# Layer 0's second norm and its FFN in one block, with the norm's statistics made tile by tile inside the attention loop

### What does this kernel compute?

```python
def _layernorm(x, axis=-1, eps=1e-05):
    m = jnp.mean(x, axis=axis, keepdims=True)
    v = jnp.var(x, axis=axis, keepdims=True)
    return (x - m) / jnp.sqrt(v + eps)

def _act_fake_quant(x, clip_factor):            # inside _L0_ffn_ref
    scale = jax.nn.sigmoid(clip_factor) * jnp.max(jnp.abs(x)) / QMAX
    return jnp.clip(_ste_round(x / scale), -QMAX - 1.0, QMAX) * scale
...
x = x + jnp.tanh(g_xattn[0]) * _L0_xattn_ref(_layernorm(x, axis=-1), ctx_1024, ctx_1024, ...)
x = x + jnp.tanh(g_ffn[0]) * _L0_ffn_ref(_layernorm(x, axis=-1), clip_x, clip_down, w_gate, w_up, w_down)
...
```

### Which lines change?

The norm's separate block is gone; its parts stand at the head of the FFN's block. Its statistics are made in the attention's loop: one tile's bn_stats and bn_aggr at each odd step, one step after that tile's addition, and the last tile's behind the loop. On VectorE the maximum comes before the copy of the first turned half, and the copy after the maximum is handed to TensorE. ScalarE has its copy of the second half before the Sigmoid, without a separate table load for it. The quantising waits for both copies.

```diff
--- before.py
+++ after.py
@@ -316,14 +316,21 @@
             sp.wait_ge(k.stored, 16)
 
 
-def norm_vector_head(v, k, tiles):
+def norm_vector_tile(v, k, t, before):
+
+    v.bn_stats(k.ln_stats[:, t, :], k.x_all[:, t, :]).then_inc(k.ln["stats_done"], 1)
+    v.wait_ge(k.ln["stats_done"], before + t + 1)
+    v.bn_aggr(k.ln_mv[:, t, :], k.ln_stats[:, t, :]).then_inc(k.ln["var_ready"], 1)
+
+
+def norm_vector_head(v, k, tiles, measured=False):
 
     ln, n = k.ln, k.ln_tiles
     stats, moments, std, rstd = k.ln_stats[:, 0:tiles], k.ln_mv[:, 0:tiles], k.stat_all[:, 0, 0:tiles], k.stat_all[:, 1, 0:tiles]
-    for t in range(tiles):
+    for t in range(0 if measured else tiles):
         v.bn_stats(stats[:, t, :], k.x_all[:, t, :]).then_inc(ln["stats_done"], 1)
     v.wait_ge(ln["stats_done"], n + tiles)
-    for t in range(tiles):
+    for t in range(0 if measured else tiles):
         v.bn_aggr(moments[:, t, :], stats[:, t, :]).then_inc(ln["var_ready"], 1)
     v.wait_ge(ln["rooted"], k.ln_calls + 1)
     v.reciprocal(rstd, std).then_inc(ln["rstd_ready"], 1)
@@ -808,6 +815,11 @@
                 v.scalar_tensor_tensor(out=k.x_all[:, i, :], in0=ps[0:TP, Y_BANK, 0:D], scalar=k.gate[:, 0:1],
                                        in1=k.x_all[:, i, :], op0=ALU.mult, op1=ALU.add).then_inc(added, 1)
 
+            def measure(i):
+
+                v.wait_ge(added, i + 1)
+                norm_vector_tile(v, k, i, k.ln_tiles + TILES_ALL)
+
             for i in range(B_ALL + PROJECT_LAG):
                 if i < B_ALL:
                     shift(i)
@@ -819,6 +831,9 @@
                     extract(i - EXTRACT_LAG)
                 if i >= PROJECT_LAG and i % 2 == 0:
                     add((i - PROJECT_LAG - 1) // 2)
+                elif i > PROJECT_LAG:
+                    measure((i - PROJECT_LAG - 2) // 2)
+            measure(TILES_ALL - 1)
 
         @block.gpsimd
         def _(pool):
@@ -951,11 +966,12 @@
     names = ("max_turned", "max_row", "max_spread", "sig_done", "xq_done",
              "up_done", "silu_done", "hidden_done", "hidden_max", "hq_done", "down_done", "steps", "added")
     s = {n: k.sem("l0f_" + n) for n in names}
-    layer_norm(k, TILES_ALL, func=ACT.Sigmoid)
 
     with nc.Block() as block:
         @block.scalar
         def _(act):
+            norm_scalar_root(act, k, TILES_ALL)
+            norm_scalar_turned(act, k, TILES_ALL, 0)
             act.activation(sig[:], W0.clip, ACT.Sigmoid).then_inc(s["sig_done"], 1)
             warm(act, k, ACT.Silu)
             for c in range(NGC):
@@ -976,6 +992,7 @@
                 pe.matmul(ps[:, 3, 256 + i:257 + i], ones[0:1, :], row[:, i:i + 1],
                           start=True, stop=True).then_inc(s["max_spread"], 1)
 
+            norm_tensor(pe, k, TILES_ALL, 0)
             spread(0, TP)
             pe.wait_ge(s["xq_done"], 1)
             for c in range(NGC):
@@ -999,10 +1016,14 @@
         def _(v):
             do = Steps(v, s["steps"])
 
+            norm_vector_head(v, k, TILES_ALL, measured=True)
+            v.wait_ge(k.ln["xn_ready"], k.ln_tiles + TILES_ALL)
             do(v.tensor_reduce(amax[0:TP, 0:1], k.xn_all, XY, ALU.max, apply_absolute_value=True))
 
             def scale(i, rows):
                 v.sem_inc(s["max_row"], 1)
+                if i == 0:
+                    norm_vector_turned(v, k, TILES_ALL, 0)
                 v.wait_ge(s["max_turned"], i + 1)
                 v.tensor_reduce(row[:, i:i + 1], ps[0:1, 3, 128:128 + rows], X, ALU.max).then_inc(s["max_row"], 1)
                 v.wait_ge(s["max_spread"], i + 1)
@@ -1013,6 +1034,7 @@
 
             scale(0, TP)
             do(v.tensor_scalar(sg[:], wsc[0:GC, 0:8], asc[0:GC, 0:1], None, ALU.mult))
+            v.wait_ge(k.ln["moved"], k.ln_moves + 2)
             do(v.tensor_scalar(xq32[:], k.xnT[:], ainv[:, 0:1], ROUND, ALU.mult, ALU.add))
             do(v.tensor_scalar(xq32[:], xq32[:], ROUND, -QMAX - 1.0, ALU.subtract, ALU.max))
             v.tensor_scalar(xq[:], xq32[:], QMAX, None, ALU.min).then_inc(s["xq_done"], 1)
@@ -1042,6 +1064,7 @@
             do(v.tensor_tensor(k.tmp, own_banks(ps), dn_row.unsqueeze(1).to_broadcast([TP, TILES, D]), ALU.mult))
             v.scalar_tensor_tensor(out=k.x, in0=k.tmp, scalar=gh[:, 0:1], in1=k.x,
                                    op0=ALU.mult, op1=ALU.add).then_inc(s["added"], 1)
+    norm_counted(k, TILES_ALL)
 
 
 def query_projection(k, tag, w_loaded, w, qT, scale, bias=None, scratch=None):
```

### What did one profiled run look like?

One profiled execution on the slowest core, in us unless ns is written; L12 is line 12 of the kernel. 1 busy time (PEld: TensorE's weight loads), 2 busy tenths in 40 slices (PEclk: granted clock), 3 DMA queues, 4 the chain that ended last, 5 costly groups with the idle time before them and its releaser, 6 DMA issues. The chain is left out here.

```text
span 559.2 us, 10352 instructions; the slowest of 8 cores (549.3 to 559.2 us)
## 1 busy us (share of the span) xinstructions
PE 417.2 (75%) x3911; PEld 274.3 (49%) x3911; DVE 394.2 (71%) x906; ACT 280.2 (50%) x490; POOL 190.6 (34%) x211
## 2 busy tenths in 40 slices
PE   7999999994527777966565999953557788888824
PEld 3556765752213645755553777832344334454401
DVE  2574666976657896895687958643356899999954
ACT  3436334443324976753133789642526576546611
POOL 4318223620001523500050010000445799768810
PEclk9888867886555998995785799985758899999975
DMA  8503940197000077504997000009495997590000
GB/s 233 162 2 55 121 74 2 31 125 173 0 1 1 2 132 90 146 2 132 258 191 171 2 25 1 2 1 274 73 114 119 118 110 88 66 102 4 1 0 5
DMA packets 14398, 44.84 MB, mean 80 GB/s; under 512 B 2554, under 2 KB 2794, under 8 KB 14236
## 3 DMA queue, kind: packets, MB, share of 16 engines
q1 hardware_dynamic: 14348, 44.18, 44.6%
HBM read 25.10 MB, written 0.06 MB: 45 GB/s over the span
## 5 line engine op out<-in xcount | busy, mean ns | idle before, releaser
L2780 ACT ACTIVATE probs<-ps 125x896 f32<-125x896 f32 x48 | 43.9, 914 | 31.9 <-PE ps L2735 31.6
L2802 DVE TENSOR_REDUCE top<-ps 125x16 f32<-125x896 f32 x48 | 51.9, 1082 | 7.4 <-PE ps L2719 7.4
L2855 POOL TENSOR_TENSOR folded<-probs 125x448 f32<-125x448 f32 x48 | 54.4, 1134 | 7.5 <-ACT probs L2780 6.2
L2735 PE MATMUL ps<-own_head,minus_top_T 128*128 128x448 bf16 x96 | 27.1, 365 | 6.6 <-ACT minus_top_T L2772 6.6
L828 POOL TENSOR_TENSOR scores<-scores,inverse 128x448 f32<-128x448 f32 x16 | 15.7, 982 | 45.9 <-DVE inverse L793 45.9
L377 ACT ACT_TABLE_LOAD x17 | 21.8, 1283 | 18.3 <-PEq L1614 11.6
L1845 DVE CUSTOM_DVE_ANT_0 parts_region<-ps,l2a_fside,l2a_row_floor 112x1000 f32<-112x1000 f32 x16 | 20.1, 1259 | 14.2 <-PE ps L1651 14.0
L2719 PEld LDWEIGHTS ps<-q_blocks,k_rows 128*128 128x128 bf16 x384 | 24.0, 99 | 11.8 <-DMA k_rows<-k_parts 2.4
L710 ACT ACTIVATE scores<-scores 128x448 f32<-128x448 f32 x16 | 9.2, 577 | 40.8 <-DVE scores L783 40.8
L2814 DVE TENSOR_REDUCE sums<-folded 125x16 f32<-125x448 f32 x48 | 29.1, 607 | 0.3 <-POOL folded L2855 0.3
L2749 PE MATMUL ps<-probs,v_scaled 125*32 125x224 f32 x384 | 28.0, 367 | 1.2 <-POOL v_scaled L2865 1.2
(11 more groups left out here) (418 smaller groups left out, 1146.7 us busy)
## 6 DMA issues: line engine op xcount, KB each, us to landing
k_rows<-parts_region SPq DMA_DIRECT2D x48, 187.5 KB, 15.7
k_rows<-k_parts SPq DMA_DIRECT2D x48, 187.5 KB, 10.2
l2a_fside<-in_fside SPq DMA_DIRECT2D x5, 656.2 KB, 17.5
experts<-in_experts SPq DMA_DIRECT2D x8, 384.0 KB, 7.5
parts_region<-in_ctxT SPq DMA_DIRECT2D x4, 750.0 KB, 12.3
l2a_fside<-in_fside SPq DMA_DIRECT2D x1, 1968.8 KB, 11.6
k_rows<-in_pack_l1a SPq DMA_DIRECT2D x2, 752.0 KB, 16.2
ctx<-in_ctxT SPq DMA_DIRECT2D x2, 750.0 KB, 9.4
```

Source lines behind the costliest of these rows:

```text
L2735: ins = pe.matmul(heads(pair_of(m)[:, a, :]), minus_T[:, m % SLOTS_S].rearrange("p a n -> p (a n)"), own_head[:, a * HEADS // 2:(a + 1) * ...
L2780: act.activation(pr[:, m % RING, :].rearrange("p (a n) -> p a n", a=2), pair_of(m)[0:CH], ACT.Exp).then_inc(exped, 1)
L2802: v.tensor_reduce(top[:, m % FOLD_RING, :].rearrange("p (a h) -> p a h", a=2), pair_of(m)[0:CH].rearrange("p a (h q) -> p a h q", q=S), X, ...
L2855: pool.tensor_tensor(folded[:, m % FOLD_RING, :].rearrange("p (h q) -> p h q", h=HEADS), z[:, :, 0:S // 2], z[:, :, S // 2:S], ALU.add).th ...
```

### What were the times without the change?

| what | value |
|---|---|
| median of three runs | 554.91 us |
| the profiled execution's own time | 560.95 us |
| its span (core 1, the slowest) | 559.2 us; all cores 549.3 to 559.2 |
| mean granted TensorE clock of that core | 0.807 |
| busy over the span: PE, DVE, ACT, POOL | 417.2, 394.2, 280.2, 190.6 us |
| ACT_TABLE_LOAD | 17 times, mean 1283 ns |

### What was predicted before the run?

TensorE was taken to pace the loop, and a single chain, mostly VectorE's, to bound what follows. Statistics 1.8 plus seam 2.5 minus loop 0.7 gave 3.6 us: 554.9 - 3.6 = 551.3 us, range 547.5 to 555.0.

### What happened to the run time?

New time over old: 0.9879, so faster.

| | kernel before | changed kernel | ratio, 95% interval |
|---|---|---|---|
| first measurement, medians of four | 555.75 us | 548.45 us (546.42 to 552.42) | 0.9879, 0.9834 to 0.9924 |
| again, both on one chip | 564.02 us | 559.35 us | 0.9917, 0.9887 to 0.9946 |
| again, both on another chip | 564.56 us | 559.35 us | 0.9937, 0.9895 to 0.9978 |
| from the last addition of the loop to the first scale, starts on VectorE, first profiles | 11.9 us | 7.4 us | |

The changed kernel is faster by 0.6 to 1.2%. The profiled execution after took 549.1 us with a span of 547.3 (core 5); before it was 560.95 and 559.2. The first is one of the four timed runs of its kernel. The second is none of them: the four of the kernel before took 552.49 to 558.46, all less than 560.95.

A forecast was written before the change was run, and what follows sets the result against it.

The forecast's parts named there:

- The likeliest case: Whole kernel: the time changes by no more than 1%, chance 0.79.
- Statistics behind the last addition: VectorE after the loop: only the last tile's statistics stay behind the last addition, 1.8 us saved.
- The seam between norm and FFN: Between normalising and first scale: in one block the maximum starts at once, 2.9 us saved, net 2.5 us.
- 0.2 us for the copy: VectorE behind the maximum: copying the turned half, 0.6 us, partly fills 0.50 us left idle, costing some 0.2 us.
- a late Sigmoid: ScalarE before the first scale: Sigmoid and table load stand behind the other half's copy, at most 0.3 us more lost.
- The step that was off: Attention's loop: seven tiles' statistics add 3.6 us of VectorE work against 15.1 us of uneven waits; 0.7 us lost.
- no later stage waits for anything of fixed time: After the changed stretch: nothing later absorbs the gain, so the 3.6 us should reach the kernel's end.

The follow-up runs named there:

- two variants of the changed kernel: Changed kernel with the copy before the maximum, one run of 550.0 us; changed kernel with each tile's bn_stats and bn_aggr made three times, one run of 556.24 us.

### Why was the prediction right, and where it was off?

The forecast was 551.3 us, 3.6 us less than before, from three terms. The first measurement gave 548.45 us, 7.3 less than the 555.75 of before, in the range of 547.5 to 555.0 but twice the gain that was forecast. The likeliest case had been a gain within 1%; the ratio was 0.9879 (0.9834 to 0.9924), just beyond that, and 0.9917 and 0.9937 in two repetitions, each with both kernels on one chip.

The main cause of the gain is that VectorE's chain between the last addition of the attention and the FFN's first scale is 4.5 us shorter: 11.9 us before, 7.4 after, within 0.1 us on every core of three profiles of each kernel. That is 0.8% of 555.75 us, and 0.9919 lies in the intervals of all three comparisons. It has the two parts that were forecast:

- Statistics behind the last addition: eight tiles, 2.33 us, become one of 0.51. Forecast 1.8 us. With the statistics alone moved into the loop and the two blocks kept, this chain was 10.1 us, 1.8 less.
- The seam between norm and FFN: maximum at once instead of 2.90 us after the normalising, less 0.2 us for the copy, and at most 0.3 for a late Sigmoid: forecast 2.5 us net. With the one block, and the statistics of all tiles still made behind the loop, the chain was 9.2 us, 2.7 less. The copy costs 0.19 us (from the maximum to the row's maximum 1.91 us for 1.72), and the Sigmoid nothing, since it ended 0.27 us before it was needed. About 2.3 us come from joining the blocks and 0.35 from taking the maximum ahead of the copy; with the copy first the chain was 7.8 us.

The step that was off is the loop. The prediction took 0.7 us as lost there, arguing that VectorE's waits for scores are uneven. Measured at a granted clock of 0.81, that of the profile from which the forecast was read, it is nothing: 36.60 us before and 36.58 after from the tenth batch's maximum to the last addition. The unevenness was right, one batch did grow by 0.4 us, but the next two took it back, the second through a wait for TensorE that was 0.65 us before and 0.23 after. The step treated a local delay as lost, where the next wait absorbs it. So at this clock the sum should have been 4.3 to 4.5 us. The waits are no wide margin, though, and they depend on the clock: in this stretch VectorE has 3.6 us of them left in the changed kernel at 0.81, and 0.8 us at 1.00. There, with three sets of statistics for each tile, 4.8 of 6.5 us of extra work appeared. What one set costs at 1.00 was not measured, so the 0.7 us may be wrong for one clock only.

The claim that no later stage waits for anything of fixed time held: in the last of these repetitions, where the chain is 4.4 us shorter, the medians of the spans are 4.2 us apart, and the times 4.7 (564.03 and 559.35).

The first measurement's 7.3 us is 2.8 more than the chain shows, and no step of the prediction accounts for them; that the time still lay in the range is in part luck. Its interval, 0.9834 to 0.9924 of 555.75 us, is a gain of 4.2 to 9.2 us and holds the 4.5, so chance among four runs of each kernel is enough to explain it. The clock is a weaker candidate than the two first profiles suggest. They differ, 0.81 and 1.00 before the changed code was reached, but the profiled execution of the kernel before (560.95 us) is none of its four timed runs, which took 552.49 to 558.46. On the two chips whose profiles all show 0.81 that kernel took 564 to 565 us. So its timed runs were probably not at the 0.81 ceiling either; their clocks are not on record. If the first set of statistics costs something at 1.00, that makes the gain smaller and not larger. The 2.8 us stay open, and so does the gain with both kernels at 1.00.

### What carries over to other kernels?

Where a block's end stands between two stages of one chain, count the time from the last needed result to the first use behind it, and the other engines' work that the end waits for: here 2.90 us, with an early table load on ScalarE inside it, most of which joining the blocks gave back. Small work that needs only one tile can go behind that tile's last step in a pipelined loop, as long as the engine still has waits in the steps that follow; look at the waits behind the longest step and not at the busy share, and at the highest clock that occurs, where they are smallest. When two kernels differ in the clock before the first changed instruction, subtract stretches between landmarks of the changed part, not spans.

### What did the runs show of the hardware?

The granted clock of busy stretches had one of two ceilings, 0.81 or 1.00, and the changed kernel has shown both: 1.00 in its first profile and 0.81 in the two others. On two chips all six profiles have 0.81 on every core between 20 and 50 us; on another, two variants of the changed kernel have 1.00 on every core between 30 and 50. All eight cores were at work in each case. The loop's first maximum came at about 56 us at 0.81 and at about 51 at 1.00. The Trainium skill, "TensorE: Matmul & The Clock Gate", Part 1, section "Seeing it yourself", describes a peak-current limit that holds a die at 13/16, or 81.2%, of the clock when three or more cores run dense matmuls, as a third state besides 1.2 and 2.4 GHz. The 0.81 agrees with that figure. That such a load always brings the limit does not agree with the two profiles at 1.00, where TensorE was busy for 18.9 of the 20 us from 30 to 50, or more, on all eight cores.

Under that ceiling the same kernel on the same chip has stretches at 0.50, the level of 1.2 GHz, in the loop's first nine batches, at places and for lengths that differ from core to core. In the changed kernel's second profile, core 0:

```profile
50.00:60.00 10.00, 8.92 (x117) 5.81 (x111) 3.77 (x5) 4.17 (x7) 4.42 (x1) 0.70 1.00 125
60.00:70.00 10.00, 10.00 (x96) 8.35 (x93) 5.28 (x10) 2.11 (x4) 1.87 (x2) 0.50 1.03 118
70.00:80.00 10.00, 10.00 (x94) 6.10 (x94) 4.75 (x10) 3.07 (x6) 1.87 (x2) 0.50 0.56 103
80.00:90.00 10.00, 10.00 (x95) 6.49 (x94) 5.56 (x12) 3.08 (x6) 1.87 (x2) 0.50 0.01 2
```

and core 7:

```profile
50.00:60.00 10.00, 8.92 (x131) 6.35 (x124) 4.62 (x7) 3.92 (x7) 4.01 (x1) 0.81 1.03 130
60.00:70.00 10.00, 9.54 (x139) 7.36 (x139) 6.89 (x15) 3.66 (x7) 2.81 (x3) 0.81 1.07 123
70.00:80.00 10.00, 9.24 (x112) 5.55 (x110) 7.73 (x17) 4.62 (x9) 2.68 (x3) 0.73 0.52 94
```

On core 0 TensorE was idle for 1.08 us up to 53.9, the clock fell at 56.5, and it stayed at 0.50 through 30 us in which it was busy throughout. On core 7 TensorE was idle for the same 1.08 us and the clock stayed at 0.81; it fell to 0.50 only behind later idle time, and for 3.4 us, between 77.3 and 80.7. So the idle time alone does not decide it, and what does is not shown here. On core 0 the loop took 81.4 us from first maximum to last addition, and on core 7 71.9. A spread of 9.5 us among cores that do the same work is twice the effect studied here.
